# Filling partition 0 of u: four small DMAs, or copies on VectorE and ScalarE

## The edit

The four DMAs on SyncE's queue, each of which copied 1,024 words from partition 1 of u to partition 0, are gone. VectorE copies the first span's words from partition 32 to partition 0 right after the second `u_low`; ScalarE copies those of the other three spans after its last `u_exp`. One semaphore counts the four copies in place of four.

```diff
-        u_fixed = [sem(f"u_fixed{c}") for c in range(SPANS)]
+        u_fixed = sem("u_fixed")
...
-            for c in range(SPANS):
-                chunk = slice(c * SPAN, (c + 1) * SPAN)
-                sp.wait_ge(u_low_ready, 2 * (c + 1))
-                sp.dma_start(u_words[0:1, chunk], u_words[1:2, chunk]).then_inc(u_fixed[c], 16)
-
...
             u_exp(6)
             u_exp(7)
+            for c in range(1, SPANS):
+                chunk = slice(c * SPAN, (c + 1) * SPAN)
+                act.wait_ge(u_low_ready, 2 * (c + 1))
+                nc.scalar.copy(u_words[0:1, chunk], u_words[32:33, chunk]).then_inc(u_fixed, 1)
...
                 if j == 0:
-                    dve.wait_ge(u_fixed[c], 16)
+                    dve.wait_ge(u_fixed, c + 1)
...
             u_low(0)
             u_low(1)
+            dve.wait_ge(u_low_ready, 2)
+            nc.vector.tensor_copy(u_words[0:1, 0:SPAN], u_words[32:33, 0:SPAN]).then_inc(u_fixed, 1)
             f_cols(1)
             r_low(0)
```

## The program it belongs to

```python
in_fts = einsum('ne,he->nh', inlayer2, W1)
f1 = in_fts @ w2 + b2
f2 = in_fts @ w3 + b3
logits = adj * (f1[:, None] + f2[None, :])
bias_mat = -1e9 * (1.0 - (adj > 0))
coefs = softmax(leaky_relu(logits, 0.01) + bias_mat, axis=1)
x = layernorm(x + coefs @ x)
...
x = layernorm(x + relu((inv_deg * A_prime @ x) @ W.T + b))    # A_prime = a*adj + (1-a)*I
x = layernorm(x + chebyshev(x, adj, theta))                   # five orders
x = layernorm(x + adj @ x)
```

## The kernel as it stood

| | |
|---|---|
| median of 3 runs | 986.08 us (985.94 to 986.12) |
| profiled execution | 985.02 us, span 983.2 us |
| TensorE busy | 941.6 us (96%) |
| VectorE busy | 450.1 us (46%) |
| ScalarE busy | 119.6 us (12%) |
| GpSimd busy | 66.1 us (7%) |
| VectorE busy, 15 to 25 us | 1.74 of 10 us |
| VectorE busy, 60 to 100 us | 39.32 of 40 us |
| TensorE busy, 150 to 250 us | 94.71 of 100 us |
| granted TensorE clock, 15 to 60 us | 0.82, 0.78, 0.83 (15:25, 25:40, 40:60) |

### Profiler output for the unedited kernel

One profiled execution on the slowest core, in us unless ns is written; L12 is line 12 of the kernel. 1 busy time (PEld: TensorE's weight loads), 2 busy tenths in 40 slices (PEclk: granted clock), 3 DMA queues, 4 the chain that ended last, 5 costly groups with the idle time before them and its releaser, 6 DMA issues.

```text
span 983.2 us, 21743 instructions
## 1 busy us (share of the span) xinstructions
PE 941.6 (96%) x9800; PEld 850.9 (87%) x9800; DVE 450.1 (46%) x1065; ACT 119.6 (12%) x281; POOL 66.1 (7%) x92
## 2 busy tenths in 40 slices
PE   4779999999899999999999999999999999999997
PEld 2568999999788888899999999899999999988886
DVE  1979999997446555311112122122221443442233
ACT  4251010010521110000000000000000000000000
POOL 1813322200000000000000000000000000000000
PEclk9889999999999999999999999999999999999999
DMA  9868999950000000000000000000000000000000
GB/s 305 75 55 96 106 121 106 121 52 22 3 1 1 1 2 1 2 1 1 1 1 1 1 1 1 1 1 1 2 1 1 1 1 2 1 6 18 23 23 22
DMA packets 24304, 29.12 MB, mean 30 GB/s; under 512 B 1568, under 2 KB 22560, under 8 KB 23712
## 3 DMA queue, kind: packets, MB, share of 16 engines
q0 software_dynamic: 17408, 16.78, 18.4%
q1 hardware_dynamic: 6528, 11.03, 3.1%
q10 hardware_dynamic: 288, 0.13, 0.0%
HBM read 76.15 MB, written 2.10 MB: 80 GB/s over the span
## 4 chain that ended last, share of the span: by engine, by line
PE 86%; DVE 9%; DMA 2%; issue 1%; ACT 1%; DVEq 0%; SPq 0%
PE bank L1309 57%; PE bank L1255 12%; DVE work L659 6%; PE bank L1148 4%; PE bank L1146 4%; PE bank L1149 4%; PE bank L1319 3%; DMA h<-h 1%; PE bank L1123 1%; PE bank L1218 1%; PE bank L1232 1%; PE bank L1188 1%; PE bank L1249 1%; DVE tmp L745 1%; DVE stats L755 1%
## 5 line engine op out<-in xcount | busy, mean ns | idle before, releaser
L1309 PE MATMUL bank<-work,adj 128*128 128x256 f16 x5120 | 580.5, 273 | 0.0
L1309 PEld LDWEIGHTS bank<-work,adj 128*128 128x128 fp8e4 x5120 | 501.2, 98 | 56.8 <-DVE work L1011 0.3
L1146 PE MATMUL bank<-xh,work 128*128 (+1 forms) x1024 | 180.3, 220 | 17.2 <-DVE work L659 17.0
L1064 DVE SCALAR_TENSOR_TENSOR h<-bank,scales,h 128x256 f32<-128x256 f32 x64 | 31.0, 484 | 340.3 <-ACT h L627 340.3
L1148 PE MATMUL bank<-xh,work 128*128 (+1 forms) x1024 | 179.8, 224 | 0.0
L1149 PE MATMUL bank<-xh,work 128*128 (+1 forms) x1024 | 179.7, 219 | 0.0
L659 DVE SCALAR_TENSOR_TENSOR work<-h,r_words,adj 128x1024 f32<-128x1024 f32 x128 | 167.1, 1345 | 13.4 <-DMA h<-h 8.7
L1255 PE MATMUL bank<-work,adj 128*128 128x257 f16 x1024 | 118.3, 274 | 0.6 <-DVE work L928 0.6
L1146 PEld LDWEIGHTS bank<-xh,work 128*128 128x128 f16 x1024 | 99.8, 97 | 21.0 <-issue 20.9
L1255 PEld LDWEIGHTS bank<-work,adj 128*128 128x128 fp8e4 x1024 | 100.3, 98 | 15.2 <-DVE work L928 0.9
L1149 PEld LDWEIGHTS bank<-xh,work 128*128 128x128 f16 x1024 | 102.5, 100 | 0.0
(11 more groups left out here) (142 smaller groups left out, 405.5 us busy)
## 6 DMA issues: line engine op xcount, KB each, us to landing
adj<-adj_blocks POOLq DMA_DIRECT2D x64, 256.0 KB, 19.6
adj<-in_t SPq DMA_DIRECT2D x4, 1024.0 KB, 8.9
adj<-x_nodes SPq DMA_DIRECT2D x4, 512.0 KB, 12.6
tmp<-x_nodes SPq DMA_DIRECT2D x4, 512.0 KB, 6.8
out<-h SPq DMA_DIRECT2D x7, 256.0 KB, 4.3
th<-theta SPq DMA_DIRECT2D x1, 320.0 KB, 19.2
out<-h SPq DMA_DIRECT2D x2, 128.0 KB, 1.8
w_sb<-w SPq DMA_DIRECT2D x1, 128.0 KB, 2.4
```

What stands on the lines that cost most here:

```text
L1064: last = stt(new_b3[:, 2 * pair:2 * pair + 2, :], sums(n)[pair][:, :, 0, :], scale, low_sums(n, pair), ALU.mult, ALU.add)
L1146: mm(att_acc(c, t), top, y_top, start=(first and t % PER_BANK == 0), stop=False, skip_group_check=True)
L1309: last = mm(sums(n)[u // 2][:, u % 2, :, :].rearrange("p q d -> p (q d)"), adj3[:, j, t * P:(t + 1) * P], src[:, j, :, :].rearrange("p q d ...
```

## Expected

VectorE was taken to set the pace at the start, waiting for a small DMA; some 5 us won there, 3 kept behind GpSimd's additions: 986.1 - 3 = 983.1 us, range 979.2 to 985.3.

## Timing with the edit

About level: a run takes 0.35% less time than it did.

The changed kernel takes 982.05 us (median of 5 runs, 980.74 to 984.2) against 985.94 (985.17 to 986.12): the ratio is 0.9965, with a 95% interval from 0.9949 to 0.9981. A second set of runs gave 981.63 against 985.56 us, ratio 0.9963 [0.9952, 0.9975]. The gain is 3.9 us.

What follows compares the result with a forecast made beforehand.

Steps and rivals of the forecast that it cites:

- the other three DMAs: Later spans: their DMAs had landed long before they were needed, so removing them gives nothing.
- ScalarE's three copies: On ScalarE before 89.92 us: copies of about 1 us each fall into its idle time of 13 us.
- The removed wait: VectorE before the first product: 8.75 us idle removed, copy at most 1.3 us; start at 20 to 21, some 5 us earlier.
- How much of it is kept: At the columns that released ScalarE at 49.34 us: a lead of 2 to 5 us, taken as 3, shifts everything behind.
- GpSimd's additions: Beside VectorE's work, 2.38 us each: from 34 to 47 us VectorE gets through only about 4.5 us of work.
- TensorE's turned rows: Needed by VectorE after its fifth product: they come at about 34 us, at 38.85 before.
- the way to a slower kernel: TensorE idles in pieces at clock 0.78 to 0.83; row matmuls double from 2 to 3.8 us more often; 988.5 us; slower 0.06.
- The sum: Whole kernel: 986.1 us less the kept lead of 3 gives 983.1; faster by over 0.2% had chance 0.7.

## Review

### Why the prediction held, and where single steps were off

**The main cause.** The kernel became 3.9 us faster (ratio 0.9965 [0.9949, 0.9981]) because the first span no longer waits for a 4 KB DMA that sat behind the weights on SyncE's queue. With VectorE's copy for the first span alone and the other three DMAs kept, the kernel took 981.74 us against 985.94; with ScalarE's three copies alone it took 985.54 (ratio 0.9994 [0.9984, 1.0003]). Issuing that one DMA from ScalarE's queue, without any copy, gave 981.64 us: it landed 5.5 us after issue instead of 10.2, and 4.7 us before the last of the weights. So the queue made the wait, and getting off it is the gain. The Trainium skill's page "DMA: Bandwidth & Descriptors", section "Queues, rings and completion order", says that SyncE and ScalarE each own a row of rings, that the rings of one row are consumed in order, and that the DMA engines go round between rows packet by packet; by that rule a small transfer passes the bulk of the other row, and the two durations agree.

**The removed wait.** The forecast put 8.75 us of idle time before the first product down to the small DMA, allowed up to 1.3 us for the copy, and expected the first product at 20 to 21 us, held by the load of adj, some 5 us earlier. The copy took 0.68 us, and the product started at 21.35 us where it had started at 25.52, held by that load: 4.2 us earlier. In this pair of traces the mechanism was right and the term a little large. The wait itself varies: in the two other traces with that DMA on SyncE's queue VectorE idled 10.3 us for it and not 8.75.

**How much of it is kept.** The forecast said that GpSimd's additions (of the features over the nodes) would eat into the lead, leaving 2 to 5 us, taken as 3, at ScalarE's step behind the copy of the sixth group of turned columns (49.34 us before). At the step behind the fourth group, before the additions, the lead over the kernel before was 3.6 to 4.2 us in all four traces in which the first wait is gone and the additions run. What was left of it:

| first wait removed by | four matmuls of one row | granted clock, 30 to 35 us | next columns at VectorE | ScalarE's step | lead there | execution |
|---|---|---|---|---|---|---|
| the change, first trace | 3.31 us | 0.73 | 37.22 us | 49.06 us | 0.28 us | 984.2 us |
| that DMA on ScalarE's queue, no copy | 2.47 us | 0.77 | 36.75 us | 47.91 us | 1.43 us | 983.31 us |
| the first span's copy alone | 1.98 us | 1.00 | 35.69 us | 46.37 us | 2.97 us | 981.85 us |
| the change, second trace | 1.98 us | 1.00 | 35.37 us | 46.18 us | 3.16 us | 981.77 us |

The step and the end move together: against the profiled execution of the kernel before (985.02 us) the four ended 0.8, 1.7, 3.2 and 3.3 us earlier. So what is left at the step does shift everything behind it. The estimate of 3 us fits two of the four; the lower end of 2 was too high for the other two. That it came out so well is in part luck: the lead that was won was nearer 4 us than 5, and the short executions lost 0.6 to 0.8 us of it and not 2.

**That the additions are what eats it** is shown by leaving them out of both kernels: a lead of 4.8 us at the first of ScalarE's steps was still 4.8 at the second. The times were 980.98 us without the change and 975.81 with it, 5.2 us apart, where with the additions the kernels lie 3.9 us apart; four runs of each scatter by up to 2.4 us, so this difference of 1.3 us alone would not show it. The clearest pair of rows is the sixth product of the changed kernel: it began at 36.31 us with the additions and took 3.95 us, and at 36.24 without them and took 1.28. The Trainium skill's page "SBUF — State Buffer", section "Who interferes with whom", states that a VectorE instruction with two inputs in SBUF contends with a GpSimd instruction that reads SBUF. The traces agree in that direction: two products that take 2.6 us alone took 9.37 beside two additions and a GpSimd multiplication of two tensors, and 4.05 beside the multiplication alone. The page also says that issue order, and not the shape of the operation, decides which of the two blocks; here the product at 36.31 us began 0.5 us before an addition and was stalled all the same (spans on GpSimd are rough).

**TensorE's turned rows** were forecast at about 34 us, 5 us earlier than before. They came at 34.92 in one execution and at 36.77 in another. Most of the difference is the clock: four row matmuls took 3.31 us in the second (granted clock 0.73 from 30 to 35 us, so in part at the lower of its two levels) and 1.98 in the first (granted clock 1.00). TensorE had been idle for 2.65 us before them in the second and for 1.02 in the first; but after 2.03 us of idle they took 1.98 us in one trace and 2.47 in another, so what lowers the clock there stays open. Matmuls slowed by the clock were named as the way to a slower kernel, 988.5 us. It does happen, but it took 1.3 us of the lead, and with most of the break between two additions missed it brought that run to 984.2 us; no run of the changed kernel was as long as the shortest of the kernel before (984.8 us).

**ScalarE's three copies** were put at about 1 us each, inside 13 us of idle time. They took 1.99 us for two and 1.04 for the third, and no loss was measured: these copies alone gave 985.54 us against 985.94. That also agrees with the forecast that the other three DMAs had cost nothing. But the room was smaller than was said: the third waits for the last piece of u and starts at 82.31 us, and a pass of 3.62 us and a table load of 1.28 now come behind it. The timeline of ScalarE, the last row before the change and the rows after it:

```profile
89.92 0.20 ACT L555 ACTIVATE small<-small 128x2 f32<-128x2 f32 x1 [13.12 <-DVE small L719]
```

```profile
72.11 1.99 ACT L542 COPY h<-h 1x1024 f32<-1x1024 f32 x2
82.31 1.04 ACT L542 COPY h<-h 1x1024 f32<-1x1024 f32 x1 [8.21 <-DVE h L678]
83.38 3.62 ACT L545 ACTIVATE work<-xh 128x4096 bf16<-128x4096 f16 x1
...
90.01 0.20 ACT L554 ACTIVATE small<-small 128x2 f32<-128x2 f32 x1 [1.61 <-DVE small L718]
```

Of the 13 us of idle before that last step 1.61 us are left.

**The sum.** 986.1 - 3 = 983.1 us was forecast, 982.05 measured. The 3 us were read off one trace of the kernel before, of 985.02 us, and taken from a median of 986.1. Against that trace the two executions at 981.8 us gained 3.2 and 3.3 us, as forecast; the rest of the 3.9 us between the medians lies in where that one trace stands among the runs of the kernel before. The longer wait for the small DMA in two other traces (10.3 us) fits this, but doesn't prove it.

### What to carry to other kernels

A tiny transfer that gates the first real work should not be issued behind bulk loads on the same queue: a copy by VectorE (0.68 us) and the other queue (5.5 us to landing in place of 10.2) were worth the same here, because both let the first product start at about the same time (21.35 to 21.92 us), when its operand's load has landed too. When work is moved forward, look at what another engine with a timetable of its own does at the new place; what the lead is worth is decided there. One profiled run may be the longest of its kernel, so compare its own time with the median before reading a gain or a loss from it.

### What the runs showed of the hardware that was not expected

Without GpSimd's additions, which feed a small term that nothing before 70 us needs, the kernel before became 5.0 us faster (980.98 us), more than the change itself gave. Which engine is stalled depends on the instruction: five GpSimd multiplications by a constant took 4.55 us beside VectorE's products before the change and 2.50 us in the first trace after it, where VectorE was mostly idle, while VectorE's products there kept their 1.3 us:

```profile
25.77 4.55 POOL L433 TENSOR_SCALAR th<-th 128x128 f32<-128x128 f32 x5
```

```profile
28.82 2.50 POOL L428 TENSOR_SCALAR th<-th 128x128 f32<-128x128 f32 x5
```

VectorE's copies of the turned columns, which read PSUM, were not stalled: with the small DMA on ScalarE's queue two of them ran from 36.75 us, beside an addition that began at 36.65, and took 0.16 and 0.15 us, while the subtraction right behind them, with two inputs in SBUF, took 2.16.

The times of the changed kernel fall in two groups: of 12 executions eight took 980.7 to 982.1 us and four 983.2 to 984.2. Of 28 of the kernel before 26 took 984.8 to 986.4 and two 987.6 and 988.0. The likely cause is that the columns now fall near a break of about 1 us between two additions: 1.85 us later at the columns became 2.88 us at the next step. Only two executions of the changed kernel were traced, one of each group.
